# A new order of all five engines' stages in an attention and FP4 feed-forward block, with one more group of identity products

## What was changed

The five strings of `ORDER` are replaced by others. They hold the same stages in another interleaving, apart from TensorE's, which has one stage "warm" more: `WARM_STAGES` goes from 11 to 12 and `HEAD_WARM` from 4 to 5. In front of the first scores TensorE's order goes from `TTkkkqqVrVqqkss` to `kTTkkqqVVrqkqkss` (T transposes of the normalized input, q products for queries and keys, V products for the values, k warm). Seven groups stand behind the last values, as before; their places among transposes (h), gate (g), up (u) and down (d) are others, and one now stands ahead of the very last down. What a stage does, its operations, sizes and buffers, and the functions that emit them, stay as they are.

```diff
--- before.py
+++ after.py
@@ -30,7 +30,7 @@
 K_PARTS = (0, 1, 0)
 ROW_TILE = 64
 ROW_GROUP = 32
-WARM_STAGES, WARM_PRODUCTS, HEAD_WARM = 11, 4, 4
+WARM_STAGES, WARM_PRODUCTS, HEAD_WARM = 12, 4, 5
 
 
 ENGINES = ("pe", "act", "dve", "pool", "sp")
@@ -58,29 +58,29 @@
 
 ORDER = {
     "pe": (
-        "TTkkkqqVrVqqkssmssTssvTrvvvssqssVqssvrvssVvssvwsvsrvsswvwwsvssvsvrssvsvswsqssvssvvsqTssvTswwsvvr"
-        "svsqVvssVsvsswqsvwssvvsswwwssvvrsspssvvqpssvvssqsvssTxsvvssgrugssvvvTugssugssvvssVuxssvvssVhssvr"
-        "vssvvhgssudqssvrvsshphvvssqgdssvrvssuguvvssqgssqvvrssvvuxpsshhvssgurssvvvgdussvvvsshhrgssvvvudss"
-        "vvvssrgssvvvuxssvvvsshrpvvvsshgugssvvvssurdhhvvvssgussvvvssdhgvvssurhxssvvvpgugussvvvssdhhssvvvg"
-        "urdssvvgussvvxssvvvsshrphguvvvssgudhssvvhgssvvussvguvvxvdhhgugukkpdkhhgugudhkhxdguguhchgkugukkhh"
-        "ddhhd"),
+        "kTTkkqqVVrqkqkssmssvssTrvTsvvsqVssqsvsvrssVsvvswsvsvrsswvsvsswvvsrsvswvssqvsqswTsvssvswssvTvwssr"
+        "vqsvvsVssVssvvsswqsswvvsswwwssvrvspssvvqspssvvssqssvvssxTssvvrgugssvvTussgugssvvssVussvvsshxVssv"
+        "vrssvvhgssqdssvvrssvvhuphgssqudssvrvssguqvvssgqssvrvssuvvssxpsshhgvrvvssugdvssvvuhssvrhgussvvvds"
+        "svvvssgrssvvvussvvvsshxrphvvvssgugussvvvssdhhvvrvssgussvvvssdhgussvvvhrxpssvvguvvssgudhhssvvvssg"
+        "rdussvvvgussvvvssxphvvssrhgssvvvugudsvvsshhgssvvvusguvvvdxhhgugukpdhkkhgugudkhhkxdguguhhkgucguhh"
+        "ddhhkd"),
     "act": (
-        "nTTfqqVVnrvssqvqssTssbTrvvssqyssbqssrVssbVsysssrwvsbwssysswsbrsssysswqssswnbsssqsTswTswrbsvvqsysV"
-        "ssbvsVsswqsswsswwsswrssnsylsqssxsssqssXsTslsggrssTygssxgssavssssVXssssrhVssyhvagvssssrqsshvvsyhs"
-        "qlssgxrsgsyssaqvgssqrsXsyshshsgsalrgysssssshvrhaxsgsyssssrgssvyssssaXhyrshsggsssslhayhrssgsssxsh"
-        "gssXrhagssgysslsshhassxrgyssgssssXahssrghlgsyshsxsahgssssgyXahhggahhlggxhhXagghhagghhahh"),
+        "nTTqqrnVfVvvvssqqssssTTbrssqvyssbVssrqssbVsysswsrvsbssysvswwbsrsswsysqnsbssqsssvwTsswTssrwbqvssy"
+        "ssVssbssVwsqswsswwssrwsnsslsyqssxssssqssXssrlTggssTxvyssgssvassgssVshXsssVarsshyssqgssryhsshvgss"
+        "lqvssxrsgsssygqassqrssysXvshsglshravssgyssvhssxrhagsysssssrgssyssshvshrXaygssgssssralhyssghsssxs"
+        "hgssrhXayssgsglshhsssasgxrsysgssssXahssghlrgssysxsshgashssgyXhahggahhlggxhhXaggahhgghahhh"),
     "dve": (
-        "aNmiTTIaqqrqqcTMTrWcqrWcWqcyrywWcwWwanrwcwWqqyycTTwWwcrqnWwqwyawwrptwlxqXptFQqlrgyugxusguTgXTouQ"
-        "nhrshgyroydunqphthqldxrgyuXgusoqgrqQupthshgyourlgxyudrshhoXygrndunguspQhrhoygugtyushdlrohgxuXdgn"
-        "husrQhopgtguyuslxdhyoyrhgnduXgusQohrptghyulgxudsXhgyhoungusQdhyhounusptodhhluxuXDdsQedouusouusoH"
-        "fdddR"),
+        "amNiITTaqqrqqMcrTTWcrqWycqWrcywWcrwawWcwqWqcywTwyTwnrWqcaWwqwnwrwwptlxptqyXFqQlyggurxusXTTguogun"
+        "hsyQrohqyrdgnhuphtguldqxrXgusgorqquyQptrhshoglugyxduyhsrhngryoXudgnuyshprQhtguogursdholghuxXdguh"
+        "rsyhQoypytgungusdhlhxgorXdungusQhpotghyyrulguxdsXhgoyhnguusdyQhhounuspthodhluxuXDdsQdouuseofuuso"
+        "HdddR"),
     "pool": (
-        "nnassssssstssssssssstssssssssnssssssttsssssssssssssssspssssnseslssessdssssxsssslssdssxsssoshssss"
-        "ssssssosshsesslrsssrssdxsssesosshssplsssssosshrsssdsxrossssshessssssswossshslssohsrssdssrxssesoh"
-        "sslsssrossdsrxshsesosssslhrdsosssssxsshroheolhrrohohrrr"),
+        "nantttsssssssssssssssssssssssssssnsssstssssssssspssssssnsssssesssslesssdssxsssslssdsssxssoshssss"
+        "ssssohssssssessrslsrssdsxssesssoshssslsssohsrsspssodssssxrsshsesssssswolshssssosrhssdssrxssseosh"
+        "lssssrssssdsorsxhessossslsshssrdsxossshroheolhrrohohrrr"),
     "sp": (
-        "ooLssrsswrssssosryyrsseyesrysssSeerasyornsslslsysdrseleysrsryeerysstslsyraryseeysnrsyeetrslyreye"
-        "rtrlyyreertdyleeyeyteltftt"),
+        "ooLssrssrwssssyrssryoysesrseSsyssareoeynllsssrseyerlyssssderyresyssrtslryrayressyenyeertslseyyrr"
+        "tyrleeeyrtlyederyeyteltftt"),
 }
 
 
```

## The program it belongs to

```python
# x: (16, 1024, 256), c: (16, 256), everything float32
mod = (silu(c) @ w_mod).reshape(16, 6, 1, 256)
sa, ca, ga, sb, cb, gb = (mod[:, i] for i in range(6))
ga, gb = (sign(v) * maximum(abs(v), 0.25) for v in (ga, gb))     # sign(0) = 1
h = layernorm(x) * (1 + ca) + sa
q, k, v = split(h @ w_attn + b_attn)                              # 16 heads of 16
att = softmax(where(causal, q @ k.T / 4, -inf))
x = x + ga * ((att @ v) @ w_proj + b_proj)
h = layernorm(x) * (1 + cb) + sb
# fp4: blocks of 16 along the last dimension, scale = max|.|/6, values to the E2M1 grid
gate, up = fp4(h) @ fp4(w_gate).T, fp4(h) @ fp4(w_up).T           # 704 wide
x = x + gb * (fp4(silu(gate) * up) @ fp4(w_down).T)
```

## Baseline

| | |
|---|---|
| time before, median of 3 | 354.59 us (354.5 to 356.8) |
| the profiled execution's own time | 354.5 us |
| its span on the slowest core (core 2) | 352.7 us |
| spans of the 8 cores | 348.1 to 352.7 us |
| mean granted TensorE clock of the cores | 0.991 to 0.999 |
| busy: TensorE / VectorE / ScalarE / GpSimd | 94% / 73% / 73% / 57% |
| sum of TensorE's idle time | 22 us of 352.7 us |

### One profiled run, no edit

How to read it: one execution, slowest core, us unless ns; L and a number is a source line. 1 busy time by engine, 2 the same in 40 slices (tenths; PEclk the granted TensorE clock), 3 DMA queues, 4 the chain that set the end, 5 groups by cost and what they waited for, 6 DMA issues and landing times. The chain is left out here.

```text
span 352.7 us, 8006 instructions; the slowest of 8 cores (348.1 to 352.7 us)
## 1 busy us (share of the span) xinstructions
PE 330.7 (94%) x2689; PEld 230.0 (65%) x2689; DVE 257.4 (73%) x529; ACT 256.6 (73%) x388; POOL 200.9 (57%) x326
## 2 busy tenths in 40 slices
PE   8878999799999999999999999999999999998893
PEld 7764543346355666667758775877776877997762
DVE  3824988868857594667749965997986998988560
ACT  8747999899999988967867877785757595343220
POOL 2032667333164618696798587968547967663630
PEclk9998999999999999999999999999999999999998
DMA  6988714326480240403712531002003000200001
GB/s 161 309 245 203 194 37 106 77 62 167 100 245 18 47 105 5 95 14 69 190 48 63 133 85 42 12 2 67 12 3 86 0 11 9 62 2 31 2 21 50
DMA packets 26177, 28.10 MB, mean 80 GB/s; under 512 B 8704, under 2 KB 17934, under 8 KB 26126
## 3 DMA queue, kind: packets, MB, share of 16 engines
q1 hardware_dynamic: 26126, 27.48, 30.3%
HBM read 10.30 MB, written 2.23 MB: 36 GB/s over the span
## 5 line engine op out<-in xcount | busy, mean ns | idle before, releaser
L1356 ACT ACTIVATE prob<-psS 128x1024 f32<-128x1024 f32 (+2 forms) x160 | 144.6, 947 | 20.1 <-PE psS L1917 16.3
L1161 POOL TENSOR_SCALAR_AFFINE_SELECT prob<-prob 128x128 f32<-128x128 f32 (+1 forms) x176 | 65.2, 401 | 42.9 <-ACT prob L1356 42.6
L1937 PE MATMUL psY<-prob,v_ones 128*17 128x256 f32 (+1 forms) x960 | 76.1, 425 | 1.7 <-POOL prob L1161 1.3
L1863 PE MATMUL psW<-wgu,xqT 128*128 128x352 f32 x384 | 70.4, 330 | 0.9 <-DVE dn_gated L1702 0.6
L1917 PE MATMUL psS<-qst,kst 64*128 64x256 f32 (+1 forms) x480 | 62.6, 354 | 6.1 <-ACT prob L1356 3.2
L1863 PEld LDWEIGHTS psW<-wgu,xqT 128*128 128x128 f32 x384 | 60.9, 188 | 6.5 <-issue 3.5
L1917 PEld LDWEIGHTS psS<-qst,kst 64*128 64x128 f32 x480 | 36.0, 185 | 43.4 <-ACT prob L1356 20.9
L1937 PEld LDWEIGHTS psY<-prob,v_ones 128*17 128x17 f32 x960 | 20.4, 96 | 34.4 <-issue 14.5
L1227 POOL TENSOR_TENSOR arena<-arena,h_scales 128x64 f32<-128x64 f32 (+1 forms) x30 | 27.7, 925 | 2.4
L884 DVE SCALAR_TENSOR_TENSOR arena<-arena,by_blocks 128x704 f32<-128x704 f32 (+1 forms) x30 | 27.4, 914 | 1.0
L1863 PE MATMUL psW<-wdown,hqT 128*128 128x256 f32 x204 | 26.5, 283 | 0.1
(11 more groups left out here) (149 smaller groups left out, 511.1 us busy)
## 6 DMA issues: line engine op xcount, KB each, us to landing
kst<-parts_k SPq DMA_DIRECT2D x48, 128.0 KB, 2.5
qst<-parts_q SPq DMA_DIRECT2D x48, 128.0 KB, 2.6
x_res<-x SPq DMA_DIRECT2D x8, 256.0 KB, 2.8
out<-x_res SPq DMA_DIRECT2D x8, 256.0 KB, 2.2
x_norm<-x SPq DMA_DIRECT2D x3, 512.0 KB, 5.6
y_all<-y_raw SPq DMA_DIRECT2D x48, 32.0 KB, 2.0
y_all<-w_mod SPq DMA_DIRECT2D x1, 1024.0 KB, 13.0
rows<-mod_dram SPq DMA_DIRECT2D x4, 256.0 KB, 4.3
```

Source lines behind the costliest of these rows:

```text
L1161: ins = nc.gpsimd.affine_select(out=tile, in_=tile, compare_op=ALU.is_ge, fill=0.0, base=0, pattern=[[0, places], [1, P]], channel_multipl ...
L1356: nc.scalar.activation(weights(n, sg, g, kb, r), score_banks(n, sg, g, kb, r), ACT.Exp, scale=D ** -0.5).then_inc(exped, 1)
L1863: last = nc.tensor.matmul(out_ap, *((a, w) if weight_moves else (w, a)), start=(i == 0), stop=(i == len(todo) - 1))
L1937: last = nc.tensor.matmul(psY[j * M:j * M + D + 1, off:off + w], v_ones[:, kb, g * GH + j, :], weights(n, sg, g, kb, r)[:, t, i * w:(i + 1 ...
```

## Forecast, written ahead of the run

The prediction took TensorE, busy for 330.7 of 352.7 us, to bound the kernel. From 354.6 us it took off 0.8 us in the head and 1.2 us of later idle time, giving 352.6 us, range 348.8 to 357.2 us.

## Timing with the edit

Slower: a run takes 1.2% more time than it did.

The changed kernel takes 359.31 us (median of 4), the kernel before took 354.54 us in the same comparison: ratio 1.0121, 95% interval 1.0068 to 1.0173. It is slower by 1.2%, or 4.3 us. The ratio leaves out executions in which a whole die ran at a lower clock, here one of 369.35 us; the other three took 358.4, 358.7 and 359.9 us.

What follows compares the result with a forecast made beforehand.

Steps and rivals of the forecast that it cites:

- the wait of 2.33 us for qst: In the head, TensorE waits for the transfer of qst; filling this probably shortens the low clock at 28 to 32 us, 0.8 us won.
- The group of identity products: In the head, four more products cost about 0.5 us, inside the 2.33 us wait if behind the last projection.
- 4.6 us of later idle time of TensorE: TensorE idle 1.8 us in 65 to 70, 1.5 in 310 to 320, 1.3 in 325 to 330 us; about 1.2 us won.
- TensorE's 22 us without work: Whole kernel: the change can gain only from this TensorE idle time and from stretches at a low clock.
- The last 10 us: End of the kernel: the same chain of transposes, down products and addition, claimed to stay, no gain.
- The way to a slower kernel that was named: 80 to 120 us: four late ScalarE exponentials lose 3.8 us, giving 358.4 us; slower by over 1% had chance 0.14.

## Looking back

### Why the prediction was wrong

The prediction was 352.6 us, 2 us faster; measured were 359.3 us, 1.2% slower than before and outside the range of 348.8 to 357.2 us.

**The main cause.** The new order costs time from about 180 us on. With the new order up to 180 us and the old one behind it, the kernel took 354.75 us, ratio 1.0034 to the kernel before. The other way round, old up to 180 us and new behind it, it took 358.63 us, ratio 1.0109; the changed kernel as a whole has 1.0121. So about 0.9 to 1.1% of the 1.2% lie behind 180 us. The last 60 us, from the last scores on, cost only 0.3% (old up to there, then new: 355.75 us); with the old order put back in that tail alone the kernel still took 358.14 us. By these times the larger part, 2.9 to 3.4 us, arises between 180 and 290 us. Cores whose mean granted clock is 0.995 or more share it out more evenly: they end at 350.0 us with the old order, 350.4 us with the new one up to 180 us, 351.6 us with the new one up to 290 us, 353.0 us with the new one throughout, and 352.0 us with the new tail alone. That the loss lies behind 180 us is shown; how it divides at 290 us is not settled, and what loses it is read from traces and not isolated.

**What happens there, as far as the traces show it.** VectorE spends longer on as many instructions. On core 3, at full clock in both kernels up to its end, 66 of them from 253 to 291 us take 34.2 us in the changed kernel and 30.6 us in the one before; over all eight cores VectorE is busy there for 33.8 to 34.2 us against 30.6 to 32.3 us. (TensorE's idle time does not grow in that stretch, 1.10 against 1.35 us; over the whole core it grows from 21.3 to 23.4 us.) The extra time sits in instructions that meet one of GpSimd's. VectorE's and GpSimd's timelines in the changed kernel, core 3:

```profile
268.46 0.81 DVE L881 TENSOR_SCALAR h_scales<-by_blocks 128x44 f32<-128x44 f32 x1
...
269.76 2.04 DVE L884 SCALAR_TENSOR_TENSOR arena<-arena,by_blocks 128x704 f32<-128x704 f32 x1
...
279.16 2.55 DVE L1619 TENSOR_TENSOR arena<-arena,rows 128x512 f32<-128x512 f32 x2
...
304.67 1.15 DVE L881 TENSOR_SCALAR h_scales<-by_blocks 128x44 f32<-128x44 f32 x1
```

```profile
267.69 1.53 POOL L1225 TENSOR_TENSOR arena<-arena,h_step 128x704 f32<-128x704 f32 x1
269.31 1.76 POOL L1227 TENSOR_TENSOR arena<-arena,h_scales 128x64 f32<-128x64 f32 x2
271.02 1.94 POOL L1171 TENSOR_TENSOR x_res<-x_res,rows 128x512 f32<-128x512 f32 x1
...
304.50 1.27 POOL L1171 TENSOR_TENSOR x_res<-x_res,rows 128x512 f32<-128x512 f32 x1
```

and VectorE's in the kernel before:

```profile
267.47 0.18 DVE L881 TENSOR_SCALAR h_scales<-by_blocks 128x44 f32<-128x44 f32 x1
268.15 1.50 DVE L884 SCALAR_TENSOR_TENSOR arena<-arena,by_blocks 128x704 f32<-128x704 f32 x1
...
277.60 1.60 DVE L1619 TENSOR_TENSOR arena<-arena,rows 128x512 f32<-128x512 f32 x2 [0.38 <-ACT arena L1375]
...
302.10 0.22 DVE L881 TENSOR_SCALAR h_scales<-by_blocks 128x44 f32<-128x44 f32 x1
```

An instruction of 0.18 us that starts at 268.46 us ends at 269.27 us, just behind GpSimd's, which ends at 267.69 + 1.53 = 269.22 us; the one at 304.67 us ends at 305.82 us, and GpSimd's at 305.77 us. These four rows alone differ by 0.63 + 0.54 + 0.95 + 0.93 = 3.05 us. It is the same throughout the profile of the changed kernel: on its 8 cores 182 instructions of VectorE took over 0.25 us longer than the lower quartile of their kind. All 182 started while one of GpSimd ran, and 173 of them ended within 0.15 us of the end of GpSimd's plus that lower quartile, as if they had begun only then. The Trainium skill, SBUF — State Buffer, section "SBUF: two separate sides", calls the port pair that VectorE and GpSimd share "an exclusive lock, not a bandwidth split": where an instruction of VectorE runs in a two-port mode, or has two inputs in SBUF and meets one of GpSimd that reads SBUF, the one that starts first holds the pair for its whole length. The trace agrees, by these ends.

Summed over all VectorE instructions from 253 to 325 us, as time above the lower quartile of the same instruction in all profiles, mean of 8 cores, such extra time is 4.0 us before and 7.2 us after. It is 7.0 us with the old order up to 180 us and then the new, and 6.9 us with the new up to 290 us and then the old (both slow); 3.8 us with the new up to 180 us and then the old, and 4.1 us with the old up to 290 us and then the new (both fast). It goes with the time in all but one kernel: with the new order up to 253 us and then the old it is 4.1 us, and the kernel is slow (358.69 us); there TensorE has a wait of 1.67 us where the orders meet. From 180 to 253 us the new order has 1.6 us less of such time, but there VectorE has 12 to 16 us of gaps in 73 to take it up, and from 253 to 291 us only 4 to 6 us in 38. Over the whole run the extra time does not follow the kernel's: it is 17.8 us before and 21.4 us after, but 20.2 us in the fast kernel with the new order up to 180 us and 19.0 us in its slow counterpart. This is read from the traces and not isolated: no run moved these instructions apart and left the rest alone. What part of the 3 us it accounts for stays open.

VectorE prepares the input of the last feed-forward tiles. Its last step for the third pair of the second sequence, and the gate products that wait for it, before and then after on core 3:

```profile
295.20 0.68 DVE L1651 TENSOR_TENSOR xqT<-psW,xqT 128x512 fp32r<-128x512 f32 x1
```

```profile
296.35 4.08 PE L1863 MATMUL psW<-wgu,xqT 128*128 128x352 f32 x24
```

```profile
298.17 0.63 DVE L1651 TENSOR_TENSOR xqT<-psW,xqT 128x512 fp32r<-128x512 f32 x1
```

```profile
298.95 4.08 PE L1863 MATMUL psW<-wgu,xqT 128*128 128x352 f32 x24
```

2.6 us are lost by then, 2.8 us at the gates of the next pair (319.89 and 322.66 us), and 3.0 us at the end.

**Step by step.**

- In the head, the wait of 2.33 us for qst and the low clock behind it were to shrink, for 0.8 us won. The low stretch at 28 to 32 us did go, and the wait, which six of the eight cores had with 0.8 to 2.8 us, is left on one, with 1.0 us. But nothing was won by it: the new order up to 180 us alone costs 0.3%. The step looked at TensorE's string alone. VectorE's string now splits the V weights ahead of rounding hT, so TensorE waits 1.5 us for hT at 15 us, and five of eight cores fall to the low clock at 17 us instead of four between 28 and 36 us. With the rounding put ahead of the splitting again no core shows the low clock at 17 us, and the kernel took 357.43 us, ratio 1.0080 against 1.0121, with intervals that overlap: the low stretch costs the slowest core between nothing and about 1.5 us. The group of identity products itself is neutral: without it the changed kernel took 357.84 us, cores at a clock of 0.995 or more end at 353.0 us either way, and no core shows a low clock at 28 to 32 us either, so the filled wait is not what removed it.
- Of 4.6 us of later idle time of TensorE 1.2 us were to be won. This is the step that failed by most. The prediction held that the change can only gain, from TensorE's 22 us without work and from low clocks; it took the idle time as a stock that a new order draws on, and gave it a sign without a row that supports one. In its place the new order lost about 3 us from 180 us on: 1.0034 with the new order up to there alone, 1.0121 with all of it. On core 3 TensorE's idle time grew from 21.3 to 23.4 us. The sum had no term for a loss in the late part; the gates of the late pairs, which wait for what VectorE and GpSimd prepare, came 2.6 to 2.8 us later, and the rows of these two engines were not read.
- The last 10 us were to stay. This held within 0.2 us: on core 3 the last transposes of TensorE start at 339.74 us before and at 342.60 us after, 10.2 and 10.4 us ahead of the end.
- The way to a slower kernel that was named, exponentials coming late between 80 and 120 us, did not occur: ScalarE's exponentials take 144.2 us against 144.6 us, and TensorE waits 1.9 us for them against 3.2 us. Its size, 3.8 us, came near the measured one by luck, as the cause was another.

### What to carry to other kernels

When all engines' orders change at once, the string of the busiest engine tells little about the time; follow one late consumer back through the engines that feed it, and look at what each pair of them does at the same moment. A wait that a move removes is won only if the next wait does not grow: taking away 1.1 us here made the following one 1.15 us longer. To find where a reordering loses, run the two orders with a change-over at a point, in both directions; the pair shows the place, and the waits where the two orders meet have to be read too, as one such place here had 1.67 us of its own.

### What the hardware showed that was not expected

- A VectorE instruction of 185 ns took up to 1.15 us when it started inside an instruction of GpSimd, and it ended 0.05 us behind it. A wider one took 2.04 us instead of 0.89 us, and GpSimd's own addition just behind it 1.94 us instead of 1.27 us. All instructions of VectorE that were stretched by more than 0.25 us overlap one of GpSimd: 18.6 per core before, 22.8 after. To overlap is not enough, though: about 335 of the 529 instructions per core do.
- A pause of TensorE was followed by a low clock on some cores and not on others: all eight cores waited for hT at 15 us; five of them, with waits of 1.3, 1.5, 1.6, 1.7 and 1.9 us, fell to the low level for 3.4 us, and three, with 1.6, 1.7 and 1.8 us, did not. With the wait down to 0.7 us at most, none did. On core 6 the one at 177 us lasted 6.8 us. Every low stretch stood at 0.50 of full clock; a slice of 0.67 is a mix. The Trainium skill, TensorE: Matmul & The Clock Gate, section "What's actually happening", says that the gate has two states alone, and the trace agrees.
- The slowest core sets the time, so a low stretch on any core counts: on cores with a mean clock of 0.995 or more the changed kernel differs by 3.0 us from the one before, in time by 4.3 us.
